# Stacking the high parts of K and Q by transfers straight from their source tiles

### What is the reference?

```python
# layer 0: x (16, 256, 512), ctx (16, 256, 512)
W  = einsum('bnc,bcm->bnm', theta_x, phi_x) / 512
wy = conv1x1(w_w, w_b, einsum('bnm,bmc->bnc', W, g_x).transpose(0, 2, 1))
x1 = batchnorm(wy) + x
# layer 1
a = layer_norm(ctx)
Q = (x1 @ Wq.T) ; K = (a @ Wk.T) ; V = (a @ Wv.T)       # split in 16 heads of 32
scores = einsum('bhtd,bhsd->bhts', Q, K) * 32 ** -0.5
out = softmax(where(mask, scores, -inf)) @ V
return x1 + tanh(gate) * (out @ Wo.T)
```

### What was edited?

The ScalarE moves (k_move, q_move) and the copies of the first 32 rows (high_again) go. A helper rows_in issues four transfers of 64 KB, one for each place of a head in its group; it is called twice with the high part and once with the low part for each half of each stack. The issue of the mask row becomes a function of its own. The semaphore of a half now counts 25 transfers where it counted 11.

```diff
-        HALF_IN = (2 * 5 + 1) * 16
+        HALF_IN = (2 * 3 * 4 + 1) * 16
...
-            def low_rows(s, half, dst, low, row, done):
-
-                after_plain(sp, done, s, half + 1)
+            def rows_in(half, dst, part, row):
                 d = dst[:, :, :].rearrange("p (f j g) t -> p f j g t", f=2, j=4)
                 for j in range(4):
                     sp.dma_start(d[row:row + DH, half, j, :, :].bitcast(F32),
-                                 low[DH * j:DH * j + DH, 2 * half:2 * half + 2, :].bitcast(F32)
+                                 part[DH * j:DH * j + DH, 2 * half:2 * half + 2, :].bitcast(F32)
                                  ).then_inc(half_in[half][0], 16)
 
-            def high_again(s, half, dst, row, moved):
-
-                after_plain(sp, moved[half], s, 4)
-                sp.dma_start(dst[row:row + DH, 8 * half:8 * half + 8, :].bitcast(F32),
-                             dst[0:DH, 8 * half:8 * half + 8, :].bitcast(F32)).then_inc(half_in[half][0], 16)
-
-            def stack_k(s, half):
+            def mask_in(s, half):
                 after_plain(sp, ST_full, s, 8 * half - 8)
...
-                low_rows(s, half, kst, ks[:, 1, :, :], 2 * DH, KL_done)
+
+            def stack_k(s, half):
+                after_plain(sp, KH_done, s, half + 1)
+                for row in (0, DH):
+                    rows_in(half, kst, ks[:, 0, :, :], row)
+                after_plain(sp, KL_done, s, half + 1)
+                rows_in(half, kst, ks[:, 1, :, :], 2 * DH)
 
             def stack_q(s, half):
-                low_rows(s, half, qst, qs[:, 1, :, :], DH, QL_done)
-                high_again(s, half, qst, 2 * DH, q_moved)
+                after_plain(sp, QH_done, s, half + 1)
+                for row in (0, 2 * DH):
+                    rows_in(half, qst, qs[:, 0, :, :], row)
+                after_plain(sp, QL_done, s, half + 1)
+                rows_in(half, qst, qs[:, 1, :, :], DH)
...
                 if nb is not None:
+                    mask_in(nb, 0)
                     stack_k(nb, 0)
                     if cb is None:
+                        mask_in(nb, 1)
                         stack_k(nb, 1)
-                    high_again(nb, 0, kst, DH, k_moved)
                     if pb is not None and cb is not None:
                         load_x(pb)
                     stack_q(nb, 0)
                     if cb is None:
                         load_x(pb)
                     else:
+                        mask_in(nb, 1)
                         stack_k(nb, 1)
-                    high_again(nb, 1, kst, DH, k_moved)
                     stack_q(nb, 1)
...
                 for k in range(8, 12):
                     exp(k)
-                    if projects:
-                        k_move(0, k - 8)
                 if projects:
                     q_high(0)
-                    q_move(0, 0)
-                    q_move(0, 1)
                 exp(12)
-                if projects:
-                    q_move(0, 2)
-                    q_move(0, 3)
                 exp(13)
                 exp(14)
                 exp(15)
                 if projects:
                     q_high(1)
-                    for j in range(4):
-                        k_move(1, j)
-                    for j in range(4):
-                        q_move(1, j)
```

More of the change, by code:

```diff
@@ L179, in two_layer_cross_attention @@
         bias_stored = sem("bias_stored", 0)
-        HALF_IN = (2 * 5 + 1) * 16
+        HALF_IN = (2 * 3 * 4 + 1) * 16
         x_in, c_in = sem("x_in", 16), sem("c_in", 16)
         half_in = [sem(f"half{i}_in", HALF_IN) for i in range(2)]
-        k_moved = [sem(f"k_moved{i}", 4) for i in range(2)]
-        q_moved = [sem(f"q_moved{i}", 4) for i in range(2)]
         mrow_in, stored = sem("mrow_in", 64), sem("stored", 16)
@@ L532, in turn @@
                 x1T_high = lambda i: high(x1T_full, CB[i], x1T, i, x1TH_done, th_full, 1)
[L534 to L543, removed]
                 def values(i):
```

### What did one profiled run look like?

The page is one execution under the profiler, slowest core; times in us unless marked ns, Lnnn a source line. Parts: engine busy times, 40 slices in busy tenths (PEclk is TensorE's granted clock), DMA queues, the critical chain, the costliest instruction groups (busy, mean ns, idle before and its releaser), DMA issues.

```text
span 776.4 us, 17717 instructions
## 1 busy us (share of the span) xinstructions
PE 751.3 (97%) x5970; PEld 641.2 (83%) x5970; DVE 587.2 (76%) x1011; ACT 517.6 (67%) x870; POOL 366.0 (47%) x366
## 2 busy tenths in 40 slices
PE   3899999999999999999999999999999999999997
PEld 3788898888888888888888889888888988888874
DVE  7567787877879687777968788786887878778675
ACT  4594857668586766867667585776758577685831
POOL 6636445444545454455454445544544455445401
PEclk9789999999999999999999999999999999999999
DMA  7350422324131342513224152322414133240320
GB/s 251 96 123 30 120 58 83 74 69 122 56 95 42 90 101 65 126 56 87 50 75 116 56 128 63 82 55 69 122 56 113 56 91 69 69 122 30 73 67 28
DMA packets 33285, 64.68 MB, mean 83 GB/s; under 512 B 7009, under 2 KB 8689, under 8 KB 31217
## 3 DMA queue, kind: packets, MB, share of 16 engines
q1 hardware_dynamic: 33264, 64.41, 30.5%
HBM read 21.90 MB, written 8.40 MB: 39 GB/s over the span
## 4 chain that ended last, share of the span: by engine, by line
PE 93%; DVE 3%; DMA 1%; issue 1%; ACT 1%; POOL 1%; SPq 1%; POOLq 0%; ACTq 0%; DVEq 0%
PE C L878 24%; PE D L878 23%; PE E L878 11%; PE ST L1033 8%; PE PV L1057 7%; PE ST L998 5%; PE D L998 3%; PE PV L1067 3%; PE PV L931 2%; PE D L887 2%; PE C L956 2%; PE PV L1012 1%; DVE mx L773 1%; DMA xin<-x 1%; DMA qst<-qst 0%
## 5 line engine op out<-in xcount | busy, mean ns | idle before, releaser
L416 POOL TENSOR_TENSOR pts<-pt 128x256 f32<-128x256 f32 x240 | 174.9, 742 | 217.0 <-ACT pt L513 142.8
L513 ACT ACTIVATE pt<-ST 128x512 f32<-128x512 f32 x248 | 138.9, 587 | 105.8 <-PE ST L1033 105.8
L729 DVE RECIPROCAL rec<-PV 128x256 f32<-128x256 f32 x62 | 109.0, 1758 | 25.8 <-PE PV L1067 22.2
L773 DVE TENSOR_REDUCE mx<-ST 128x2 f32<-128x512 f32 x160 | 106.7, 683 | 12.6 <-PE ST L998 10.7
L878 PE MATMUL C<-wv,cs 128*128 128x512 f32 x384 | 109.2, 395 | 0.0
L878 PE MATMUL D<-cs,wk 128*128 128x256 f32 x768 | 102.6, 283 | 0.0
L878 PE MATMUL D<-xs,wq 128*128 128x256 f32 x768 | 100.8, 281 | 0.0
L878 PE MATMUL E<-wo,os_ 128*128 128x512 f32 x360 | 99.7, 399 | 0.2 <-DVE res L793 0.2
L878 PEld LDWEIGHTS D<-cs,wk 128*128 128x128 f32 x768 | 96.6, 191 | 0.3
L1033 PE MATMUL ST<-qst,kst 99*128 99x256 f32 x496 | 96.5, 292 | 0.0
L878 PEld LDWEIGHTS D<-xs,wq 128*128 128x128 f32 x768 | 95.0, 188 | 0.0
(11 more groups left out here) (119 smaller groups left out, 1187.0 us busy)
## 6 DMA issues: line engine op xcount, KB each, us to landing
cin<-ctx SPq DMA_DIRECT2D x16, 512.0 KB, 3.5
xin<-x SPq DMA_DIRECT2D x16, 512.0 KB, 4.4
kst<-ks SPq DMA_DIRECT2D x128, 64.0 KB
kst<-kst SPq DMA_DIRECT2D x32, 256.0 KB
qst<-gp SPq DMA_DIRECT2D x128, 64.0 KB
qst<-qst SPq DMA_DIRECT2D x32, 256.0 KB
out<-res SPq DMA_DIRECT2D x15, 512.0 KB, 3.0
pt<-wkT SPq DMA_DIRECT2D x1, 1024.0 KB, 7.3
```

What stands on the lines that cost most here:

```text
L416: pool.tensor_tensor(pts[:, k % 4, :], pt[:, k % 8, 0:C], pt[:, k % 8, C:2 * C], ALU.add).then_inc(pts_done[0], 1)
L513: act.activation(pt[:, k % 8, :], TB[k % len(TB)][:, :], ACT.Exp, scale=SCALE).then_inc(exp_done[0], 1)
L729: dve.reciprocal(rec[:, :], src[:, C:2 * C]).then_inc(rec_done[0], 1)
L773: dve.tensor_reduce(mx[:, :, n], SB[n][:, :].rearrange("p (a s) -> p a s", a=2), AX.X, ALU.max).then_inc(max_done[0], 1)
```

### What were the times without the change?

| | |
|---|---|
| median of 3 runs | 779.59 us (777.86 to 780.05) |
| span of the profiled execution | 776.4 us |
| PE busy | 751.3 us (97%) |
| DVE busy | 587.2 us (76%) |
| ACT busy | 517.6 us (67%) |
| POOL busy | 366.0 us (47%) |
| moved by DMA | 64.68 MB, mean 83 GB/s |

### What happened to the run time?

The edit cost 26.6% of the run time.

The kernel after takes 987.5 us (median; 983.2 to 988.9) against 779.82 us before. The ratio is 1.266, with a 95% interval of 1.2623 to 1.2696. The forecast was 942 us with a range of 905 to 985, so the direction was right and the time lies just above the range.

The account below looks back on a forecast made before the run. TensorE was taken to bound the kernel before, and SyncE's longer queue to stall it 10.2 us x 15 turns, 153 us; some 5 us for the first turn and a little for the clock gave 942 us, range 905 to 985.

Parts of the forecast that it names:

- What sets the end: SyncE's one queue: 50 issues a turn for the stacks where 22 stood, all in order, so the delay is never caught up.
- The price of an issue: SyncE's queue: each issue for the stacks takes 0.61 us, read from four issues in 2.46 and 2.44 us.
- the landing: Between the last issue needed and the scores: about 2 us until the transfer has landed, an estimate.
- The opposite case named in the forecast: SyncE's queue: back-to-back issues take a third of 0.61 us, the 5.3 us of waits vanish, 774 us; faster given chance 0.03.
- The stall: TensorE ahead of scores 0 and 8: scores 8 about 10 us later, first 3 us included; 10.2 us x 15 turns, 153 us.
- the first turn: The first turn, outside the 15 others: some 5 us more.
- The clock: TensorE's clock falling in the stalls: would add a little to the time.
- The relief of ScalarE: Sixteen ScalarE moves a turn removed, about 10 us of its work, but ScalarE is off the path.

### Why was the prediction right in direction and short in size?

In what follows, scores 0 and scores 8 are the first matmuls of a turn that need the first and the second half of the stacks, and the mask row is the first transfer of a turn that SyncE issues for the stacks.

- **What sets the end.** The forecast was that SyncE's queue becomes the limit, since 48 transfers a turn follow one another in it where 20 stood. That was right, and it is the main cause of the measured outcome. A middle turn has its issues from 503.50 to 536.23 us with hardly a gap; scores 8 start 1.57 us later, and the next turn's first issue has to wait for TensorE again. From the mask row to scores 8 it took 34.3 us a turn, where it took 23.4 before. With a quarter of the transfers issued by ScalarE instead, with the same bytes and the same engines, the kernel took 854.3 us in place of 987.5. With 16.8 MB less in the same number of transfers it took 987.0 us, no less. So the issues in one queue cost the time, and neither the bytes nor the DMA engines do.
- **The price of an issue.** 0.61 us was forecast from four issues in 2.44 to 2.46 us; twelve in a row took 7.5 us, 0.63 us each. For the landing 2 us were estimated; scores 0 and scores 8 started 1.5 and 1.6 us after the end of the last issue that they needed. The opposite case named in the forecast, that back-to-back issues go out in a third of that time, did not occur.
- **The stall.** 153 us over 15 turns, 10.2 us each, and 5 us for the first turn were forecast. Over these 15 turns the way from the mask row to scores 8 grew by 163.2 us (351.9 to 515.1), 10.9 us each, and the start with the first turn grew by 13.6 us. The mechanism held; the size was short by 10 and by 9 us, and for the first turn no working was given. That the time in which TensorE was not busy grew by 156.7 us, close to the 158 forecast, is a coincidence: in some turns slow matmuls ahead of scores 8 took up part of the wait. Scores 8 came 34.23 us behind the mask row in a turn whose mean clock was 0.86 up to there, and 34.30 us in one with 0.95.
- **The clock, the step that failed.** The forecast said that a clock that falls in the stalls "would add a little", and its sum leaves about 4 us for it. It added 32 us. In the idle 8 us ahead of scores 8 the granted clock falls from 2.4 to 1.2 GHz, and the work behind them ran 3.42 us in one turn and 6.94 us in the next at a mean of 0.53 and 0.55. The DMA engines' busy share there was 0.00, so the transfers do not slow it. From scores 8 to the next mask row, where TensorE does not wait for the stacks, the 15 turns took 379.9 us in place of 347.9. With the 8 us filled by products whose results nobody uses, the clock stayed full there and the same stretches took 347.6 us; the idle time is shown to be the cause of all of the 32 us. That kernel took 968.3 us, only 19.3 us less, since the filler itself held up scores 8 (by 11.9 us over the 15 turns). In all TensorE was busy 52.2 us longer for the same 5970 matmuls; the other 20 us cost nothing, as nearly all of them lie ahead of scores 8, in time that would have been waited.
- **The relief of ScalarE.** It was put off the path and given nothing in the sum. With the moves and the waits for them left out of the kernel before, the time fell from 779.4 to 776.3 us. Right, and small beside 208 us.

The sum was short by some 46 us: about 28 us for the clock, 10 us for the queue in 15 turns and 9 us for the first turn. The term that was mis-sized most is the clock: about 4 us allowed, 32 us measured. That the time comes out only just above the range says little for the sum, as all three terms missed to the same side.

### What carries over to other kernels?

Count the issues of a queue, not its bytes: multiply them by the duration of one in the trace, and see whether the result fits between the event that frees the buffers and the wait that needs them. When a change makes a bound TensorE wait in every turn, price the work behind the wait at the lower clock too, but only where no later wait for the same queue takes the loss up; here that added 32 us to the 177 us of the stalls. Where many small transfers must go out, a second issuing engine that has time at that moment gives back most of it (133 of 208 us here).

### What was not expected of the hardware?

- The time of an issue does not go with its bytes. In a middle turn the load of x, 512 KB, took 0.39 us to issue, a transfer of 64 KB 0.59 us (one of 32 KB too, in the kernel that moved half of each high part), and the mask row of 8 KB 0.72 us. What in the shape of a transfer sets it was not tried.
- A stall of about 2.7 to 3.1 us ahead of scores 0 left the clock full in one turn of the kernel after (1.00 for the 8.20 us behind it). In another turn of the same kernel, from 444.98 us on, the clock was at a mean of 0.50 for the 3.41 us behind it, and at 0.52 to 0.54 for some 3.4 us with ScalarE issuing a quarter of the transfers and with the wait of scores 8 filled by products. What decides between the two stays open.
